# Route scores and values from one product per token tile, with the address matrix folded into the route tables

**Profile.** How to read it: one execution, slowest core, us unless ns; L and a number is a source line. 1 busy time by engine, 2 the same in 40 slices (tenths; PEclk the granted TensorE clock), 3 DMA queues, 4 the chain that set the end, 5 groups by cost and what they waited for, 6 DMA issues and landing times. The chain is left out here.

```text
span 1043.2 us, 16740 instructions
## 1 busy us (share of the span) xinstructions
PE 872.7 (84%) x4904; PEld 482.6 (46%) x4904; DVE 825.7 (79%) x1878; ACT 675.0 (65%) x1474; POOL 414.6 (40%) x350
## 2 busy tenths in 40 slices
PE   3899999999689999999999999859897985888502
PEld 1677777775312222222222222236666874876401
DVE  5666667778779898887888898349869979987896
ACT  4787778875257777776777787847253876766220
POOL 4488787777350000000000000000277740877885
PEclk9799999999869999998999999969998998989755
DMA  4555543172162424242323330000012441543223
GB/s 153 117 117 117 115 102 84 43 159 82 32 200 67 104 60 91 61 87 66 71 59 74 68 68 2 2 19 1 11 51 80 125 115 47 115 91 73 34 27 99
DMA packets 98386, 80.57 MB, mean 77 GB/s; under 512 B 9650, under 2 KB 94720, under 8 KB 98048
## 3 DMA queue, kind: packets, MB, share of 16 engines
q1 hardware_dynamic: 87040, 71.17, 28.0%
q0 software_dynamic: 11264, 8.43, 4.6%
HBM read 46.13 MB, written 32.85 MB: 76 GB/s over the span
## 5 line engine op out<-in xcount | busy, mean ns | idle before, releaser
L938 DVE TENSOR_REDUCE mx<-banks 128x1 f32<-128x512 f32 x480 | 300.4, 683 | 45.2 <-PE banks L1058 44.0
L1017 ACT ACTIVATE probs<-banks 128x512 f32<-128x512 f32 x512 | 268.6, 601 | 99.2 <-PE banks L1058 98.1
L1058 PE MATMUL banks<-qs,ks 74*128 74x512 bf16 x512 | 160.2, 393 | 4.8 <-ACT probs L1017 4.6
L1458 POOL DMA_INDIRECT x_all<-ys,index x64 | 118.9, 1858 | 65.5 <-DMA ys<-yg 42.5
L566 ACT ACTIVATE w<-banks,C 128x128 f32<-128x128 f32 x384 | 109.6, 373 | 50.5 <-PE banks L646 46.3
L1058 PE MATMUL banks<-probs,vw 128*32 128x512 f32 x1024 | 139.6, 618 | 0.1
L908 POOL COPY vw<-v_all 128x512 f32<-128x512 f32 (+1 forms) x8 | 4.9, 611 | 273.0 <-PE banks L1058 273.0
L1058 PEld LDWEIGHTS banks<-qs,ks 74*128 74x128 bf16 x512 | 35.9, 97 | 156.4 <-ACT probs L1017 111.7
L1443 POOL DMA_INDIRECT xs<-rows,index x64 | 74.6, 1166 | 82.8 <-DVE gate_hi L1572 64.0
L334 POOL TENSOR_TENSOR w<-w 128x512 f32<-128x512 f32 x64 | 81.9, 1280 | 53.8 <-ACT w L566 45.1
L1973 PE MATMUL banks<-w,hid 128*128 (+1 forms) x616 | 81.1, 288 | 23.7 <-ACT hid L1846 23.6
(11 more groups left out here) (240 smaller groups left out, 1654.9 us busy)
## 6 DMA issues: line engine op xcount, KB each, us to landing
ks<-qk_parts SPq DMA_DIRECT2D x48, 192.0 KB
qs<-qk_parts SPq DMA_DIRECT2D x144, 64.0 KB
leading<-lead SPq DMA_DIRECT2D x64, 128.0 KB, 2.4
lead<-leading SPq DMA_DIRECT2D x32, 256.0 KB, 2.9
qk_parts<-lead SPq DMA_DIRECT2D x48, 128.0 KB, 2.4
xs<-zrow SPq DMA_DIRECT2D x10, 580.5 KB, 7.9
xg<-xs SPq DMA_DIRECT2D x22, 258.0 KB, 3.3
ys<-yg SPq DMA_DIRECT2D x22, 256.0 KB, 2.4
```

What stands on the lines that cost most here:

```text
L938: v.tensor_reduce(mx[:, o, at:at + 1], s_bank[slot(S_RING, par, o, u)], AX.X, ALU.max).then_inc(s_free, 1)
L1017: act.activation(probs[:, s % 2, j, :], e_bank[slot(E_RING, par, o, s * QUAD + j)], ACT.Exp, scale=SCALE).then_inc(exp_done, 1)
L1058: return nc.tensor.matmul(out, lhsT, rhs, start=start, stop=stop)
L1458: pool.indirect_dma_start(x_all[:, i * P:(i + 1) * P], None, ys[h][:, :], bass.IndirectOffsetOnAxis(index[:, h, c, k:k + 1], 0), compute_o ...
```

**Timings so far.**

| what | value |
|---|---|
| measured time, median of 3 | 1044.71 us (1042.1 to 1045.55) |
| time of the profiled execution | 1044.94 us |
| its span | 1043.2 us |
| busy: TensorE | 872.7 us (84%) |
| busy: VectorE | 825.7 us (79%) |
| busy: ScalarE | 675.0 us (65%) |
| busy: GpSimd | 414.6 us (40%) |
| mean granted TensorE clock | 0.929 |

**Reference program.**

```python
xn = layernorm(x)                        # 4096 tokens x 128
q, k, v = split(xn @ w_qkv)              # 128 x 384
xa = xn @ P_w.T                          # address, 64 numbers a token
C1, C2, C3 = (top3_softmax(xa @ U.T) for U in (U1, U2, U3))   # 12 experts each
h = gelu(mixture(xn, C1, W1))            # sum over experts of C[:, e] * (xn @ W[e].T)
y = mixture(h, C2, W2) + C3 @ b2
x = x + attention(q, k, v) + y           # then a second layer, which the change leaves alone
```

**Patch.** The address matrix (64 x 128) and the three route tables (36 x 64) are multiplied once, before block 0, into a 128 x 36 matrix; it is laid beside the 128 value columns as `w_sv` (128 x 164). Each token tile then has one product with 164 columns that yields scores and values; two tiles share a bank. The address stage, the score stage and the value stage go; a pair of score-and-value stages comes at s = 4 and 5. ScalarE copies the values of both pairs at s = 6, and VectorE copies the scores of each pair once that pair's values are copied. The bank counts change with it.

```diff
-    xa, C3T = spare[0:DA, 0:NTOK], spare[0:L + 1, NTOK:2 * NTOK]
+    Pw, C3T, w_sv = spare[0:DA, 0:P], spare[0:L + 1, NTOK:2 * NTOK], spare[:, 2 * NTOK:2 * NTOK + SV]
...
             def keep_scores(b):
-                v.wait_ge(bank_full[0], 4 * b + 2)
-                v.tensor_copy(Z[:, :, :].rearrange("p a e -> p (a e)"), prep_bank[0][:, 0:NT * NR * L]).then_inc(bank_free[0], 1)
-                v.wait_ge(bank_free[0], 4 * b + 2)
+                for pair in range(2):
+                    v.wait_ge(v_kept, 2 + 2 * b + pair + 1)
+                    v.tensor_copy(Z[:, pair * 2 * NR:(pair + 1) * 2 * NR, :].rearrange("p (k r) e -> p k (r e)", k=2),
+                                  prep_bank[1 - pair][:, 0:2 * SV].rearrange("p (k c) -> p k c", k=2)[:, :, 0:NR * L]).then_inc(bank_free[1 - pair], 1)
+                for pair in range(2):
+                    v.wait_ge(bank_free[1 - pair], (4 - pair) * b + 1 + pair)
...
-            def address(b):
-                act.wait_ge(bank_full[1], 4 * b + 1)
-                act.activation(xa[:, :], prep_bank[1][0:DA, :], ACT.Copy).then_inc(bank_free[1], 1)
+            def turn_address():
+                act.wait_ge(folded, 1)
+                act.activation(Pw[:, :], prep_bank[1][0:DA, 0:P], ACT.Copy).then_inc(v_kept, 1)
+
+            def fold():
+                act.wait_ge(folded, 2)
+                act.activation(w_sv[:, 0:NR * L], prep_bank[1][:, P:P + NR * L], ACT.Copy)
+                act.activation(w_sv[:, NR * L:SV], wqkv[:, 2 * P:3 * P], ACT.Copy).then_inc(v_kept, 1)
+
+            def values(b):
+                for pair in range(2):
+                    act.wait_ge(bank_full[1 - pair], (4 - pair) * b + 1 + pair)
+                    act.activation(tok(v_all, b, pair * 2 * P, 2 * P).rearrange("p (k d) -> p k d", k=2),
+                                   prep_bank[1 - pair][:, 0:2 * SV].rearrange("p (k c) -> p k c", k=2)[:, :, NR * L:SV], ACT.Copy).then_inc(v_kept, 1)
...
             deviation(1, 0, 1)
+            turn_address()
             norm(0)
+            fold()
             evacuate_norm(0)
-            address(0)
+            values(0)
             high_weights(0)
             high_weights(1)
...
             weights_transposed(0)
-            values(0)
...
-            def address(b):
-                pe.wait_ge(xnT_ready, b + 1)
-                mm(claim(b, 1)[0:DA, :], PwT[:, :], xnT[:, :]).then_inc(bank_full[1], 1)
-
-            def scores(b):
-                pe.wait_ge(bank_free[1], 4 * b + 1)
-                o = claim(b, 2)
-                for t in range(NT):
-                    last = mm(o[:, t * NR * L:(t + 1) * NR * L], xa[:, t * P:(t + 1) * P], UT[:, :])
-                last.then_inc(bank_full[0], 1)
+            def fold():
+                pe.wait_ge(proj_loaded, 16 * NPROJ)
+                nc.tensor.transpose(prep_bank[1][0:DA, 0:P], PwT[:, :], ident[:, :]).then_inc(folded, 1)
+                pe.wait_ge(v_kept, 1)
+                mm(prep_bank[1][:, P:P + NR * L], Pw[:, :], UT[:, :]).then_inc(folded, 1)
+
+            def scores_values(b, pair):
+                if pair == 0:
+                    pe.wait_ge(xnT_ready, b + 1)
+                if b == 0 and pair == 0:
+                    pe.wait_ge(v_kept, 2)
+                o = claim(b, 1 + pair)
+                for k in range(2):
+                    t = 2 * pair + k
+                    last = mm(o[:, k * SV:(k + 1) * SV], xnT[:, t * P:(t + 1) * P], w_sv[:, :])
+                last.then_inc(bank_full[1 - pair], 1)
...
-            def values(b):
-                o = claim(b, 6)
-                for t in range(NT):
-                    last = mm(o[:, t * P:(t + 1) * P], xnT[:, t * P:(t + 1) * P], wqkv[:, 2 * P:3 * P])
-                last.then_inc(bank_full[0], 1)
...
             pe.wait_ge(ident_loaded, 16)
+            fold()
             transpose_norm(0)
-            pe.wait_ge(proj_loaded, 16 * NPROJ)
-            address(0)
-            scores(0)
+            for pair in range(2):
+                scores_values(0, pair)
             queries_keys(0, 0)
```

More of the change, by code:

```diff
@@ L157, in prepare_and_mix @@
     UT = sb("UT", [DA, NR * L])
+    SV = NR * L + P
     b2 = sb("b2", [L + 1, P])
@@ L196, in prepare_and_mix @@
     rstd_ready = sem("rstd_ready")
+    folded, v_kept = sem("folded"), sem("v_kept1")
     h_bank_t, h_bank_g, h_bank_x = h_bank[:, 0:P], h_bank[:, P:2 * P], h_bank[:, 2 * P:3 * P]
@@ L524, in evacuate_norm @@
             def evacuate_norm(b):
-                act.wait_ge(bank_full[0], 4 * b + 1)
-                ge(act, bank_full[0], 4 * (b - 1) + 4)
+                act.wait_ge(bank_full[0], 3 * b + 1)
+                ge(act, bank_full[0], 3 * (b - 1) + 3)
+                ge(act, bank_full[1], 4 * (b - 1) + 2)
                 act.activation(xnT[:, :], prep_bank[0], ACT.Copy).then_inc(xnT_ready, 1)
@@ L531, in evacuate_norm @@
                 act.activation(x_high[:, b % 2, :], prep_bank[0], ACT.Copy).then_inc(x_high_ready, 1)
-            def address(b):
-                act.wait_ge(bank_full[1], 4 * b + 1)
-                act.activation(xa[:, :], prep_bank[1][0:DA, :], ACT.Copy).then_inc(bank_free[1], 1)
+            def turn_address():
[10 more added lines that the diff above has]
+                                   prep_bank[1 - pair][:, 0:2 * SV].rearrange("p (k c) -> p k c", k=2)[:, :, NR * L:SV], ACT.Copy).then_inc(v_kept, 1)
             def high_parts(b, w):
-                act.wait_ge(bank_full[1 - w], 4 * b + (2 if w == 0 else 3))
+                act.wait_ge(bank_full[1 - w], 4 * b + 2 if w == 0 else 3 * b + 3)
                 ge(act, parts_stored, STORES * b)
@@ L551, in weights_transposed @@
                 act.activation(C3T[0:L, :], prep_bank[1][0:L, :], ACT.Copy).then_inc(bank_free[1], 1)
-            def values(b):
-                act.wait_ge(bank_full[0], 4 * b + 4)
-                act.activation(tok(v_all, b), prep_bank[0], ACT.Copy).then_inc(bank_free[0], 1)
             def scale_bank(g, k):
@@ L579, in norm @@
                 act.wait_ge(rstd_ready, 1 + (b > 0))
-                ge(act, bank_full[0], 4 * (b - 1) + 1)
+                ge(act, bank_full[0], 3 * (b - 1) + 1)
                 for t in range(NT):
@@ L586, in middle_part @@
             def middle_part(b, w):
-                act.wait_ge(bank_free[1 - w], 4 * b + (2 if w == 0 else 3))
+                act.wait_ge(bank_free[1 - w], 4 * b + 2 if w == 0 else 3 * b + 3)
                 act.activation(split[:, w, 1, :], resid[:, w, :], ACT.Copy).then_inc(mid_ready, 1)
@@ L592, in prepare @@
                     evacuate_norm(b)
-                if s == 5:
-                    address(b)
+                if s == 6:
+                    values(b)
                 if s == 9:
@@ L606, in prepare @@
                     weights_transposed(b)
-                if s == 19:
-                    values(b)
                 if s == 21 and b + 1 < NB:
@@ L640, in claim @@
             def claim(b, k):
-                ge(pe, bank_free[k % 2], 4 * b + k // 2)
+                ge(pe, bank_free[k % 2], 4 * b + k // 2 if k % 2 else 3 * b + k // 2)
                 return prep_bank[k % 2]
@@ L697, in expert_bank @@
                     if layer == 1:
-                        pe.wait_ge(bank_free[0], 4 * (i // NT) + 1)
+                        pe.wait_ge(bank_free[0], 3 * (i // NT) + 1)
                     else:
@@ L736, in first_scores @@
                 if u < 2:
-                    pe.wait_ge(bank_free[u], 4 * NB)
+                    pe.wait_ge(bank_free[u], (3 + u) * NB)
                 elif u % 2 == 0:
@@ L747, in prepare @@
                 if s == 4:
-                    address(b)
-                if s == 6:
-                    scores(b)
+                    scores_values(b, 0)
+                if s == 5:
+                    scores_values(b, 1)
                 if s == 10:
@@ L756, in prepare @@
                     transpose_weights(b)
-                if s == 18:
-                    values(b)
                 if s == 20:
```

**Predicted.** The prediction took TensorE to bound the mixture, busy 33.45 of 35 us. From 1044.7 us it took 10 us for the mixture and added 1.5 us for block 0: about 1036 us, range 1030 to 1042.

**After the run.** New time over old: 1.0079, so slower.

The changed kernel took 1053.57 us (median, 1051.76 to 1053.9) against 1044.51 us: a ratio of 1.0079, 95% interval 1.0066 to 1.0092. It is 9 us slower. The forecast was 10 us less in the mixture and 1.5 us more in block 0, about 1036 us.

A forecast was written before the change was run, and what follows sets the result against it.

The forecast's parts named there:

- TensorE's saving: Per 512-token block, three stages of 3.21 us give way to products of 1.36 us: about 1.85 us saved, about 13 us in seven.
- What the waits would take back: In the mixture, shorter stages cover less of the waits on hidden layer and added rows: some 3 us off, 10 us remain.
- Block 0: Preparation before the mixture: later high weights shift GpSimd's weight subtraction and VectorE's score subtraction; 1.5 us booked lost.
- the first links: In block 0, ScalarE's high weights begin near 16.5 us, not 12.67 us; GpSimd's weight subtraction shifts by nearly 4 us.
- The other side: Whole 4 us shift reaches the mixture's start; waits for VectorE and GpSimd retake TensorE's time: about 1047 us; slower 0.04.

**Why the prediction was wrong.**

**Main cause.** The kernel became 9.1 us slower because the change moved a VectorE instruction onto a GpSimd instruction, in each of the blocks 1 to 7 of 512 tokens, in a part of VectorE's queue that TensorE waits for. The score subtraction (scores less their largest, both sources in SBUF) took 0.31 us before; after the change it begins 0.20 us behind GpSimd's addition of two banks and ends 0.16 us behind it, 1.23 us long. With the scores read from PSUM instead, the same subtraction beside the same addition took 0.37 us and the kernel 1045.38 us: 8.2 of the 9.1 us were gone. The Trainium skill, page "SBUF — State Buffer", section "Who interferes with whom", says that a VectorE instruction with two SBUF inputs contends with a GpSimd instruction that reads SBUF, and one with at most one SBUF input, outside the 2-port modes, does not. The traces agree, with 1.23 against 0.37 us.

The lost time is not all in the collision itself. In the two periods (from one block's preparation to the next) that stayed at full clock, reading PSUM saved 0.67 and 0.69 us; seven blocks at that rate are 4.8 us, an estimate. Most of the rest came back where a half clock had followed the longer waits (below) and no longer did; no run parts the two.

**TensorE's saving: right.** The prediction took 3.21 us of products out of a block and put 1.36 us in, 1.85 us less; the new products measured 1.44 us. A full-clock period less its waits for VectorE was 29.67 - 1.55 = 28.12 us before and 29.90 - 3.72 = 26.18 us after: 1.94 us less.

**What the waits would take back: the step that failed.** The prediction said that TensorE bounds and neither ScalarE nor VectorE does, going by busy time (28 and 25 of 35 us for these two), and took off 3 us in all for lost cover of the waits. The mean hid the stretch that counts. From the low part of the hidden layer to the addition to the token rows, both of which TensorE waits for, VectorE needed 5.77 us before and 6.98 us after, of which 0.92 us is the collision and 0.21 us the second copy of scores. TensorE now came to that stretch sooner and found it longer: its waits for VectorE grew from 1.55 to 3.72 us a block, 2.17 us against a saving of 1.94 us. From 45 to 320 us these waits grew from 11.9 to 21.3 us, 9.4 us where 3 us had been taken off. The collision alone does not explain the missing gain of 10 us: with the scores read from PSUM the waits are still 3.02 us and the period is 29.23 us, so that of the saving about 0.4 us a block remains, and the time is that of the kernel before. VectorE's stretch was what held TensorE: with the mask of chosen experts made by one comparison, which takes twelve match-and-replace pairs out of it, the wait for the token rows fell to 0.24 us and the changed kernel took 1039.64 us, collision and all. But with that mask the unfolded kernel took 1038.42 us (1036.14 to 1046.02), so the fold brought no measurable gain there either, although its periods were shorter, 28.0 against 28.8 us. With the scores read from PSUM and block 0's start mended as well, the folded kernel's period was 27.7 us and its time 1036.85 us (1029.21 to 1042.45). That the fold can bring a whole kernel the forecast gain is not shown.

**Clock.** That TensorE's clock could fall was not in the prediction at all. In block 1 a wait of 3.49 us was followed by 5 us at half clock (granted clock 0.50, the lower of its two levels), and the period from block 1 to block 2 took 3.23 us more than before; of that, 2.55 us went when the subtraction read PSUM. In four of the next six blocks the waits of 2.35 to 2.37 us were followed by products at half clock; the three whole periods with such a stretch took 30.21, 30.29 and 30.76 us, the two without one 29.90 us.

**Block 0: near in size, right in the first links.** The prediction booked 1.5 us lost, because ScalarE would make the weights' high parts later and GpSimd's subtraction of the weights and VectorE's score subtraction would shift with them. GpSimd's subtraction did move by 4.45 us; it held up not the score subtraction, which just slipped in ahead of it, but two mask instructions (1.43 and 3.41 us, 0.31 us each before). The mixture began 1.09 us later, block 1's transposes 2.17 us later. With the high weights made between the two pairs of values the mixture began 2.0 us sooner and the time hardly moved, 1052.7 us (1053.57 us without that).

**The other side.** The prediction's way to a slower result was the late start of block 0 plus freed time lost to waits in each block, at 1047 us. The waits came, but lengthened by each block's own collision, which it had priced only for block 0.

The phase came from two small shifts: counted from the first copy of scores, VectorE's subtraction came 0.28 us later and GpSimd's addition 0.35 us sooner. That was read from the traces and not tried by itself.

**What to carry to other kernels.**

In this kernel a stage taken from the bounding engine paid only up to the next wait in that stretch. So follow each of its present short waits (here 0.55 and 1.0 us a block) back through the other engine's queue, and take the room from there, not from the engine's mean busy share. Where VectorE and GpSimd work side by side, a shift of half a microsecond can put two instructions on top of each other, as here 0.28 and 0.35 us did; look for instructions whose duration differs between blocks or runs, and where the data is in PSUM still, let the one on the path read it there. Before betting on a saving, shorten the queue that is waited for too: here the mask by one comparison alone, on the kernel before, gave 0.45% (ratio 0.9955, 0.993 to 0.998).

**What the hardware showed unexpectedly.**

And one and the same wait of TensorE, 2.35 to 2.37 us, was followed by full clock in two blocks (0.68 us for the next product) and by half clock in four (1.19 us for the next product in three of them; granted clock 0.50).
